# Second expert layer: rows weighted by slot, summed in memory by the scatter, then one copy to the output

**Profiler page.** The page is one execution under the profiler, slowest core; times in us unless marked ns, Lnnn a source line. Parts: engine busy times, 40 slices in busy tenths (PEclk is TensorE's granted clock), DMA queues, the critical chain, the costliest instruction groups (busy, mean ns, idle before and its releaser), DMA issues.

```text
span 884.2 us, 13454 instructions
## 1 busy us (share of the span) xinstructions
PE 784.5 (89%) x4594; PEld 639.0 (72%) x4594; DVE 556.6 (63%) x1284; ACT 454.0 (51%) x982; POOL 250.6 (28%) x181
## 2 busy tenths in 40 slices
PE   6887999989999899999899989999995429999991
PEld 5766788877888778988788878888884325666661
DVE  6667758677686776777768667898795651122113
ACT  3565747757566576576667436646433203323320
POOL 1005201044010160110511326666761012333310
PEclk9898999999999999999999999999997658999996
DMA  6010000010000100000200045556635501111104
GB/s 261 1 37 1 1 1 1 14 48 1 1 1 1 60 3 1 1 1 1 82 1 1 19 131 192 177 154 201 183 107 214 214 15 35 46 43 45 47 7 142
DMA packets 22274, 55.08 MB, mean 62 GB/s; under 512 B 2909, under 2 KB 8414, under 8 KB 21056
## 3 DMA queue, kind: packets, MB, share of 16 engines
q1 hardware_dynamic: 17728, 46.75, 15.5%
q0 software_dynamic: 2208, 5.12, 2.0%
q10 hardware_dynamic: 2272, 2.36, 0.8%
HBM read 49.76 MB, written 5.37 MB: 62 GB/s over the span
## 4 chain that ended last, share of the span: by engine, by line
PE 70%; DVE 16%; ACT 5%; DMA 4%; issue 3%; POOL 0%; SPq 0%; DVEq 0%; ACTq 0%; POOLq 0%
PE ps L1419 15%; PE ps L1420 14%; PE ps L1421 14%; PE ps L1797 9%; PE ps L1524 5%; PE ps L1815 5%; DVE mx L1000 3%; DVE pT_lo L1014 2%; DMA wbc<-combine 2%; PE ps L1664 1%; DVE o_f L1102 1%; PE ps L1807 1%; PE ps L1651 1%; DMA wqkv_raw<-in_w_attn 1%; DVE fc L1183 1%
## 5 line engine op out<-in xcount | busy, mean ns | idle before, releaser
L692 ACT ACTIVATE prob<-ps,negb,rqs 128x128 f32<-128x128 f32 (+7 forms) x128 | 106.7, 834 | 73.5 <-DVE negb L1005 72.7
L490 POOL TENSOR_TENSOR oT_lo<-o_f,oT_hi 128x512 fp32r<-128x512 f32 x32 | 41.9, 1308 | 281.0 <-ACT oT_hi L771 281.0
L681 ACT ACTIVATE pT_hi<-ps 128x512 fp32r<-128x512 f32 (+1 forms) x192 | 88.7, 491 | 62.4 <-PE ps L1524 56.4
L1000 DVE TENSOR_REDUCE mx<-ps 128x1 f32<-128x128 f32 (+7 forms) x128 | 96.4, 753 | 24.2 <-PE ps L1516 22.7
L1014 DVE TENSOR_TENSOR pT_lo<-ps,pT_hi 128x512 fp32r<-128x512 f32 (+1 forms) x192 | 99.8, 547 | 2.4 <-ACT pT_hi L681 2.2
L1797 PE MATMUL ps<-wgu,xgT 128*128 x184 | 88.5, 605 | 1.0 <-ACT xgT L844 1.0
L1524 PE MATMUL ps<-ident,prob 128*128 128x128 f32 x576 | 86.4, 276 | 0.9 <-DVE qT_lo L1036 0.6
L1419 PE MATMUL ps<-pT_hi,v_hi 128*128 128x512 f32 x192 | 73.6, 383 | 15.1 <-DVE pT_lo L1014 15.1
L516 POOL TENSOR_TENSOR w_sp<-w_raw,w_sp 128x768 fp32r<-128x768 f32 x34 | 68.2, 2007 | 47.1 <-ACT w_sp L666 47.1
L1419 PE MATMUL ps<-kT_hi,qT_hi 128*128 128x512 f32 (+1 forms) x192 | 70.4, 367 | 5.5 <-ACT prob L692 3.7
L1398 DVE TENSOR_TENSOR hid<-fa,ps 128x512 f32<-128x512 f32 x23 | 15.8, 687 | 93.0 <-PE ps L1797 93.0
(11 more groups left out here) (250 smaller groups left out, 2014.9 us busy)
## 6 DMA issues: line engine op xcount, KB each, us to landing
w_raw<-in_ffn SPq DMA_DIRECT2D x34, 384.0 KB, 6.5
wbc<-combine SPq DMA_DIRECT2D x32, 256.0 KB
wgu<-in_gate_up SPq DMA_DIRECT2D x8, 1024.0 KB, 12.0
wdn<-in_down SPq DMA_DIRECT2D x8, 512.0 KB, 10.4
wqkv_raw<-in_w_attn SPq DMA_DIRECT2D x4, 768.0 KB, 4.2
wo_raw<-in_w_out SPq DMA_DIRECT2D x4, 512.0 KB, 3.2
wmod_t<-in_wmod SPq DMA_DIRECT2D x1, 1536.0 KB, 14.2
x<-in_x ACTq DMA_DIRECT2D x2, 512.0 KB, 7.0
```

What stands on the lines that cost most here:

```text
L490: nc.gpsimd.tensor_tensor(oT_lo[:, m % HPG, :], o_f[:], oT_hi[:, m % HPG, :], ALU.subtract).then_inc(oT_lo_done, 1)
L681: nc.scalar.activation(pT_hi[:, unit % NUNITS, 0:nb, qi * P:(qi + 1) * P], ps[:, ROTATING[place % 3], 0:nb * P].rearrange("p (j t) -> p j ...
L692: nc.scalar.activation(prob[:, n % 3, 0:w], ps[:, pair:pair + 2, :].rearrange("p b k -> p (b k)")[:, 0:w], ACT.Exp, bias=negb[:, n % 2:n % ...
L1000: nc.vector.reduce_max(mx[:, i:i + 1], ps[:, pair:pair + 2, :].rearrange("p b k -> p (b k)")[:, 0:w], AX.X).then_inc(row_max, 1)
```

**Timings so far.**

| what | value |
|---|---|
| median of 3 runs | 888.38 us (887.94 to 889.82) |
| the profiled execution's own time | 887.78 us |
| its span in the profile | 884.2 us |
| PE busy | 784.5 us (89%) |
| DVE busy | 556.6 us (63%) |
| POOL busy | 250.6 us (28%) |
| mean DMA rate | 62 GB/s |

**Reference program.**

```python
router_logits = x @ gate_weight.T
probs = softmax(router_logits)
top_v, top_i = top_k(probs, 2)
top_v = top_v / top_v.sum(axis=-1, keepdims=True)
combine_w = einsum('tke,tk->te', one_hot(top_i, 8), top_v)
def expert_step(acc, (gu, dp, w)):
    gate, up = split(x @ gu.T, 2, axis=-1)
    return acc + w[:, None] * ((silu(gate) * up) @ dp.T)
...
x = x + gb * expert_layer(h)
```

**Change tried.** The sum over a token's two choices is no longer made by DVE at the end but in memory, by the scatter.

A new memory tensor `sums1` has 1024 rows for the tokens and 128 spare rows. SP stores each half of `x` there once it is final (a new semaphore `x_final` takes the place of a link in `state_added`), and 128 rows of anything finite into the spare rows. The scatter adds to memory (`compute_op=ALU.add`) and its row number is the token, so both choices of a token go to one row; for this each scatter waits until the one before has landed (`yo_out`). An empty slot adds its row into a spare row of its own, so all 128 rows of each block are written.

Since the rows are summed as they come, each must carry its weight. PE spreads the pair weights to slots with the same one-hot tables, 48 matmuls: each weight is split into three bf16 parts (`pw_top`, `pw_rest`), times `block_eq`. DVE copies the result to `wslot`, and `expert_out` multiplies by `wslot` and the gate row in one operation. At the end one DMA copies the token rows of `sums1` to the output, issued as 16 rows of 16384 numbers. The four loads, their 16 DVE operations and the two stores are gone.

```diff
@@ -455,20 +456,17 @@
+            sums1_rows = sums1_d[0:T, :].rearrange("(t p) d -> p t d", p=P)
+            for h in range(2):
+                sp.wait_ge(x_final, h + 1)
+                sp.dma_start(sums1_rows[:, 4 * h:4 * h + 4, :], x[:, 4 * h:4 * h + 4, :]).then_inc(x_in_sums, 16)
+            sp.dma_start(sums1_d[T:T + SLOTS1, :], x[:, 0, :]).then_inc(x_in_sums, 16)
+
             for b in range(NYO):
                 sp.wait_ge(yo_out[b], 16 * len(range(b, NB1, NYO)))
-            pairs1 = pairs1_d.rearrange("(k t p) d -> k p t d", k=TOPK1, p=P)
-            for hf in range(2):
-                for k in range(TOPK1):
-                    sp.dma_start(y_pair[k][:, 4 * hf:4 * hf + 4, :],
-                                 pairs1[k, :, 4 * hf:4 * hf + 4, :]).then_inc(y_in[2 * hf + k], 16)
-
-            out_rows = out_d.rearrange("(t p) d -> p t d", p=P)
-            for hf in range(2):
-                sp.wait_ge(x_out, hf + 1)
-                sp.dma_start(out_rows[:, 4 * hf:4 * hf + 4, :], x[:, 4 * hf:4 * hf + 4, :]).then_inc(stored, 16)
-            sp.wait_ge(stored, 32)
-
+            sp.dma_start(out_d.rearrange("(p t) d -> p (t d)", p=P),
+                         sums1_d[0:T, :].rearrange("(p t) d -> p (t d)", p=P)).then_inc(stored, 16)
+            sp.wait_ge(stored, 16)
...
@@ -576,9 +574,14 @@
                     pool.wait_ge(y_ready, d + 1)
+                    if d == 0:
+                        pool.wait_ge(slots_ready, 2)
+                        pool.wait_ge(x_in_sums, 48)
+                    else:
+                        pool.wait_ge(yo_out[(d - 1) % NYO], 16 * ((d - 1) // NYO + 1))
                     nc.gpsimd.indirect_dma_start(
-                        out=pairs1_d, out_offset=bass.IndirectOffsetOnAxis(ap=pair_i[:, d:d + 1], axis=0),
-                        in_=yo[:, d % NYO, :], in_offset=None, bounds_check=TOPK1 * T - 1, oob_is_err=False
+                        out=sums1_d, out_offset=bass.IndirectOffsetOnAxis(ap=pair_i[:, d:d + 1], axis=0),
+                        in_=yo[:, d % NYO, :], in_offset=None, compute_op=ALU.add
                     ).then_inc(yo_out[d % NYO], 16)
...
@@ -1230,7 +1233,8 @@
                                                          ALU.mult, ALU.add)
-                link(ins)
+                ins.then_inc(x_final, 1)
+                dve.wait_ge(x_final, h + 1)
...
@@ -1340,6 +1344,7 @@
+            link(nc.vector.tensor_scalar(spare_row[:], row_id[:], float(P), None, ALU.add))
             dve.wait_ge(counted1, 1)
...
@@ -1378,17 +1383,32 @@
             link(nc.vector.tensor_scalar(token_f[:], code[:], float(T - P), None, ALU.add))
-            link(nc.vector.tensor_scalar(empty[:], code[:], 0.0, float(UNUSED), ALU.is_equal, ALU.mult))
-            nc.vector.tensor_scalar(token_i[:], token_f[:], T - 1, None, ALU.bitwise_and)
-            nc.vector.scalar_tensor_tensor(pair_i[:], code[:], -float(P), empty[:], ALU.add,
-                                           ALU.add).then_inc(slots_ready, 1)
+            link(nc.vector.tensor_scalar(token_i[:], token_f[:], T - 1, None, ALU.bitwise_and))
+            nc.vector.tensor_scalar(empty[:], code[:], 0.0, spare_row[:, 0:1], ALU.is_equal,
+                                    ALU.mult).then_inc(slots_ready, 1)
+            dve.wait_ge(slots_ready, 1)
+            link(nc.vector.tensor_copy(code[:], token_i[:]))
+            nc.vector.tensor_tensor(pair_i[:], code[:], empty[:], ALU.add).then_inc(slots_ready, 1)
+
+            pair_w = wpair[:].rearrange("p k t -> p (k t)")
+            link(nc.vector.tensor_copy(pw_top[:], pair_w))
+            link(nc.vector.tensor_tensor(pw_rest[:, 0, :], pair_w, pw_top[:], ALU.subtract))
+            link(nc.vector.tensor_copy(pw_top[:], pw_rest[:, 0, :]))
+            link(nc.vector.tensor_tensor(pw_rest[:, 1, :], pw_rest[:, 0, :], pw_top[:], ALU.subtract))
+            for part, w in enumerate((pair_w, pw_rest[:, 0, :], pw_rest[:, 1, :])):
+                ins = nc.vector.tensor_tensor(block_w[:, :, part, :], block_eq[:],
+                                              w.unsqueeze(2).to_broadcast([P, PAIRS, NB1]), ALU.mult)
+            ins.then_inc(weights_spread, 1)
+            dve.wait_ge(weights_mapped, 1)
+            nc.vector.tensor_copy(wslot[:], ps[:, 3, 0:NB1]).then_inc(weights_copied, 1)
+            dve.wait_ge(weights_copied, 1)
...
                     dve.wait_ge(yo_out[b % NYO], 16 * (b // NYO))
-                nc.vector.tensor_tensor(yo[:, b % NYO, :], ps[:, 2 + b % 2, 0:D], gates[:, 3, :],
-                                        ALU.mult).then_inc(y_ready, 1)
+                nc.vector.scalar_tensor_tensor(yo[:, b % NYO, :], ps[:, 2 + b % 2, 0:D], wslot[:, b:b + 1],
+                                               gates[:, 3, :], ALU.mult, ALU.mult).then_inc(y_ready, 1)
...
@@ -1401,15 +1421,6 @@
-            for hf in range(2):
-                for k in range(TOPK1):
-                    dve.wait_ge(y_in[2 * hf + k], 16)
-                    if k:
-                        dve.wait_ge(y_summed, hf + 1)
-                    for t in range(4 * hf, 4 * hf + 4):
-                        ins = nc.vector.scalar_tensor_tensor(x[:, t, :], y_pair[k][:, t, :], wpair[:, k, t:t + 1],
-                                                             x[:, t, :], ALU.mult, ALU.add)
-                    ins.then_inc(x_out if k else y_summed, 1)
...
@@ -1781,6 +1792,12 @@
             ins.then_inc(mapped, 1)
+            pe.wait_ge(weights_spread, 1)
+            for j in range(PAIRS):
+                for part in range(3):
+                    ins = nc.tensor.matmul(ps[:, 3, 0:NB1], slot_hot[:, j, :], block_w[:, j, part, :],
+                                           start=(j == 0 and part == 0), stop=(j == PAIRS - 1 and part == 2))
+            ins.then_inc(weights_mapped, 1)
...
@@ -1809,6 +1826,8 @@
                 pe.wait_ge(hidT_ready, b + 1)
+                if b == 1:
+                    pe.wait_ge(weights_copied, 1)
                 if b >= 2:
...
@@ -1903,7 +1922,7 @@
     rows1 = nc.dram_tensor("rows1", (T, D), F32, kind="Internal").ap()
-    pairs1 = nc.dram_tensor("pairs1", (TOPK1 * T, D), F32, kind="Internal").ap()
-    program(nc, *aps, out, wt0, rows1, pairs1)
+    sums1 = nc.dram_tensor("sums1", (T + SLOTS1, D), F32, kind="Internal").ap()
+    program(nc, *aps, out, wt0, rows1, sums1)
     r = run_bass_kernel_spmd(nc, [{"in_" + k: v for k, v in ins.items()}], core_ids=[0])
```

17 lines of the change are left out of this document (9 added, 8 removed).

**Effect.** Change in run time: -0.74%.

The changed kernel takes 881.63 us (median of 6 runs, 880.13 to 884.75) beside 888.34 us of the kernel before: the ratio is 0.9926, 95% interval 0.9906 to 0.9946, so 0.7% faster. The forecast was 885.1 in 881.0 to 891.0: the sign is right, but the gain of 6.7 us is twice the 3.3 forecast, and the time lies 0.6 us inside the range.

The account below looks back on a forecast made before the run. TensorE was taken to set the pace of the 23 blocks, with a 14.2 us tail behind the last scatter. Terms -7.2 + 2.9 + 1.0 = -3.3 from the median 888.38 gave 885.1 us, range 881.0 to 891.0.

Parts of the forecast that it names:

- The tail's loads and adds: Behind the last scatter: one memory-to-memory copy replaces 14.2 us of loads, adds and stores, leaving 7.0; -7.2 us.
- the copy: At the end: 1 MB from memory to memory, taken as 6.5 us, between 4.4 and 8.5.
- the high bound: Final copy at 8.5 us: 2.5 fixed plus 4 x 1.5, if reading and writing shared the rate of reading alone.
- The scatter: At the last two blocks: accumulating scatters that wait for one another land the last at 872.9, not 870.0; +2.9 us.
- L: Accumulating scatter's time from issue to landing, taken as 3.7 us, between 2.8 and 4.9.
- the 0.76: Before a scatter's start: GpSimd's waking time in us, added behind the landing of the scatter ahead.
- The weights: Turn from routing to blocks: 48 slot-weight matmuls, 1.75 us at 36 ns each, delay the first transposes; +1.0 us.
- the low bound: Turn to the blocks: the slot weights delay the first transposes by only +0.6 us.
- A: Run of blocks: the scatter chain becomes the pace if L exceeds 5.06; slower, 898.2 us with 5.5; chance 0.16.
- B: Scatter and final copy: both costs near upper ends, giving back the tail's gain; 887.9 to 890.1 us; chance 0.22.
- D: Tail: the copy doesn't start early or runs on few engines; 7.0 becomes 14 and more, time 892; chance 0.04.
- C: Scatter, copy and clock: L 2.8, copy 4.4, full clock earlier; -8.7, or 879.7 us; chance 0.08.
- the copy's low end: Final copy at 4.4 us: a store's 2.9 plus 1.5.

Follow-up runs that it names:

- the end alone: The kernel before with only its end changed: one 1 MB copy replaces the four loads, 16 adds and two stores; 881.45 us, ratio 0.9922.
- the two sums: The changed kernel with even and odd blocks scattered into separate sums, each scatter waiting for the last but one; 880.80 us, ratio 0.9919.
- the second's: The changed kernel, unedited, timed again in five rounds beside the kernel before; 883.41 us beside 888.18, ratio 0.9943.
- the doubled chain: The changed kernel with each block's rows added twice, one scatter behind the other's landing; 950.55 us in one run.

**Why the prediction was right.**

Three stretches make up map to end, read from the two traces (us, rounded):

| stretch | before | changed | difference | forecast |
|---|---|---|---|---|
| map to the last block's rows | 144.5 | 145.3 | +0.8 | +1.0 |
| last rows to last landing | 2.8 | 5.3 | +2.5 | +2.9 |
| last landing to end of span | 14.2 | 6.2 | -8.0 | -7.2 |
| map to end | 161.6 | 156.8 | -4.8 | -3.3 |

**The tail's loads and adds, forecast -7.2.** Right in kind, short by 0.8: 14.2 became 6.2 in the change, and 6.3 with the end alone. The term that was mis-sized is the copy, 5.8 us where I took the middle of two far bounds, 6.5. The premise of the high bound was wrong, that reading and writing share the rate of reading alone. The copy's queue, in a window of 20 us of the changed kernel (packets, MB, share of 16 engines):

```profile
q1 hardware_dynamic: 32, 1.05, 15.0%
```

That is 3.0 us for each engine, as long as two loads of 512 KB need at 1.5 us each. The loads were the nearer row: 2.5 that don't grow and two times 1.5 are 5.5. The Trainium skill, DMA: Bandwidth & Descriptors, section Latency and other measured facts, with its section Anatomy of one DMA (which is on transfers that GpSimd issues; SP issued this one) made it an estimated 6.9; the eight traces with the copy have 5.8 to 6.1, below that.

**The scatter, forecast +2.9.** L was taken as 3.7 and is 3.6 to 4.0, mostly 3.8; the last one was to start at 869.2 less 864.73, 4.5 us behind the one ahead, and starts 4.49 behind it. That landing and waiting count twice is shown by the kernel without the add and by the two sums: of the 2.6 that the add costs between rows and landing, 1.3 is the wait. The term came out at 2.5 rather than 2.9: without the bounds check the last scatter but one starts 0.5 us earlier behind its rows, which I had not seen as a part of the 0.76. That L itself was right is partly luck. I took it near a plain transfer of 128 rows at 2.8; a plain scatter of 128 rows takes 2.4, and the add 1.3 more, for which I had no row. Nor is the empty scatter mostly issue, as I read it: 0.98 of 2.08 is less than half.

The Trainium skill, Collectives: The Full Stack, section The bandwidth ceiling, by which an add costs one more source read, would have had a block's rows cost double. They cost 0.3 us in a plain scatter (2.4 against the empty 2.1) and 1.1 in an accumulating one (3.77 against 2.71), more than three times as much, and the empty accumulating scatter is dearer by 0.6 as well, which is all in GpSimd's part (1.55 against 0.98). So here it doesn't agree in size; what the trace shows instead is three times the packets, also for a block without rows.

**The weights, forecast +1.0.** The transposes are delayed by 0.6, the low bound: the 48 matmuls take 30 ns each, as the 8 columns wide ones did, not 36. Between 8 and 23 columns the width made no difference here; at 46 it did (50 ns). At the last block's rows the changed kernel is 0.5 and 0.8 behind in its two traces, and the end alone, which has no weights, is 0.5 behind too, with its later clock. So +0.6 is what is read at the turn; how much of it arrives at the end can't be told from these traces.

**The sum.** -3.3 forecast, -4.8 by the traces. The mechanism, a tail replaced, a chain hidden under the pitch and paid twice at the end, is the one that was forecast. Each of the three terms erred to the dear side, so the errors added up instead of cancelling; that the time still lies in the range is owed to the range's width. The first comparison's 6.7 us and the second's 4.8 hold the runs' spread ahead of the map and outside the span.

**The rivals.** A, the chain as the pace, didn't come: 4.4 against 5.82, and the doubled chain shows that it would have cost about what was said. B and D didn't come. C, more than I said, was nearer than its 0.08: the copy's low end was the right side, and the clock had no part in it, since it rose 0.9 us later behind the map than before.

**What to carry to other kernels.**

A sum that is made at the end by loading rows back, adding and storing can be made by the transfers that write the rows, if something is there to hide the chain that this needs: compare a scatter's time with its waking (here 4.4 us) to the pitch of the work (5.8), and count the last two at the end in full. Then ask whether the copy behind it is needed at all: adding in the output itself was worth about 5 us more, 3.3 of it the copy and 1.5 the empty slots, which that kernel leaves out again. A stage's gain is read from one event to another inside the trace, when runs of one kernel differ by as much as the gain.

**What the runs showed of the hardware that was not expected.**

- An accumulating scatter of 128 rows of 1 KB lands 3.77 us behind its issue, a plain one 2.41; without any row 2.71 and 2.08. GpSimd itself is busy 1.55 to 1.6 us for one, 0.97 to 1.0 for the other. The one goes as 144 packets, the other as 48, for the same bytes.
- With a bounds check a scatter starts 0.76 us behind its rows, without one 0.28, adding or not. Behind the landing of the scatter ahead it is 0.8 with the check and 0.73 without.
- One copy of 1 MB within memory, issued as 16 rows of 64 KB, takes 5.8 to 6.1 us, 3.0 to 3.2 of it busy time of the DMA engines.
- With unchanged work ahead of it TensorE's full clock came 11.4 us behind the map in one trace and 12.4 in another; the second eight gate matmuls took 3.80 and 4.32 us.
- Behind the last scatter into the output 2.9 us of span are left though no transfer follows; between span and time lie 1.8 to 1.9 us in most kernels, 1.8 to 3.6 in the runs of the kernel before, and 1.8 to 3.3 in those of the end alone. Neither is explained.
